# Two attention layers in a row: the transposes of a group's row maxima placed one step later

## The edit

TensorE's call of `turn()`, the transposes of the next group's maxima, stood at the end of the end step in which VectorE combines the maxima (`s == rows_from`). It now stands at the head of the next end step of the same layer, ahead of its row tile. In a paired slot, the other layer has a step of its own in between: by `PAIR_END`, (0,0) lies between (1,0) and (1,1), and (1,2) between (0,2) and (0,3). In the lone stage of layer 0 it stands behind that next step's matmuls, and there ScalarE's copy of the rows stands behind the exponential of the last bank tile, and not ahead of it. The turns of an image's first group (`first_end`) stay as they were.

```diff
--- before.py
+++ after.py
@@ -470,6 +470,9 @@
 
                 s = NC - PER + k
                 rows_from = T[layer] - PER
+                lone = layer == 0 and two_rows
+                if not lone and s == rows_from + 1 and g + 1 < NG:
+                    turn()
                 if s < rows_from and g + 1 < NG:
                     row_bank(b, g + 1, k, two_rows)
                 if s >= rows_from and g + 2 < NG:
@@ -490,7 +493,7 @@
                 weigh_tile(b, layer, g, s - late)
                 if late and s == T[layer] - 1:
                     weigh_tile(b, layer, g, s)
-                if s == rows_from and g + 1 < NG:
+                if lone and s == rows_from + 1 and g + 1 < NG:
                     turn()
 
             def turn_rows(layer, b, g, turn_seen, seen):
@@ -818,15 +821,17 @@
                 act.activation(acc_sb[layer][:, 0:ACC[layer]], acc_ps[layer][:, 0:ACC[layer]], ACT.Copy)\
                     .then_inc(acc_free[layer], 1)
 
-            def end_step(layer, b, g, k):
+            def end_step(layer, b, g, k, lone=False):
 
                 tile = NC - PER + k + 2
-                if g + 1 < NG and tile == T[layer] - 1:
+                if not lone and g + 1 < NG and tile == T[layer] - 1:
                     max_rows(b, layer, g + 1)
                 if tile < NC:
                     exp_tile(b, layer, g, tile)
                 elif tile < T[layer]:
                     exp_bank(b, g, tile - NC)
+                    if lone and g + 1 < NG and tile == T[0] - 1:
+                        max_rows(b, 0, g + 1)
                 elif g + 1 < NG:
                     exp_tile(b, layer, g + 1, tile - T[layer])
                 if g + 1 < NG and layer == 0 and tile == T[0]:
@@ -926,7 +931,7 @@
                 for t in range(2, NC - PER + 2):
                     exp_tile(b, layer, g, t)
                 for _, k in SOLO_END[layer]:
-                    end_step(layer, b, g, k)
+                    end_step(layer, b, g, k, layer == 0)
                 take_sums(b, layer, g)
                 if layer == 0 and g == NG - 1:
                     image_hi(b + 1, 0)
```

## The program it belongs to

```python
# layer 0: x is (8, 64, 64, 64)
f = einsum('bcn,bcm->bnm', theta_x, phi_x)
y = einsum('bnm,bcm->bcn', softmax(f, -1), g_x)
f1 = einsum('bcn,ck->bnk', phi_x, mb)
y1 = einsum('bnk,ck->bcn', softmax(f1 * inter ** -0.5, -1), mb)
x = conv1x1(y, W_w, W_b) + x + conv1x1(y1, Wz1_w, Wz1_b)
# layer 1
adj = softmax(einsum('bic,bcj->bij', g_x, xf), -1)     # g_x = xf transposed
x = transpose(einsum('bij,bjc->bic', adj, g_x @ weight)) + x
```

## Where the time went without the edit

| | before |
|---|---|
| median of 3 runs | 5462.27 us (5459.57 to 5468.29) |
| the profiled execution, its time | 5482.67 us |
| its span | 5480.9 us |
| TensorE matmul busy | 4918.6 us (90%) |
| VectorE busy | 4559.7 us (83%) |
| ScalarE busy | 3490.5 us (64%) |
| GpSimd busy | 3463.2 us (63%) |
| chain that ended last | TensorE 66%, VectorE 25%, ScalarE 3%, issue 3%, GpSimd 2% |
| granted TensorE clock, mean | 0.955 of full speed |

### Profiler output for the unedited kernel

How to read it: one execution, slowest core, us unless ns; L and a number is a source line. 1 busy time by engine, 2 the same in 40 slices (tenths; PEclk the granted TensorE clock), 3 DMA queues, 4 the chain that set the end, 5 groups by cost and what they waited for, 6 DMA issues and landing times.

```text
span 5480.9 us, 131423 instructions
## 1 busy us (share of the span) xinstructions
PE 4918.6 (90%) x54408; PEld 2978.1 (54%) x54408; DVE 4559.7 (83%) x7688; ACT 3490.5 (64%) x5313; POOL 3463.2 (63%) x3054
## 2 busy tenths in 40 slices
PE   5877999889998899978999789997999979999899
PEld 2443666546665466644666456663566535666466
DVE  7878999789986899878998789987899778997676
ACT  4666666666666666666666666666666666666555
POOL 4666666666666666666666666666666666666433
PEclk8988999989999899999999899998999989999999
DMA  0000000000000000000000000000000000000000
GB/s 21 11 7 1 8 7 7 5 4 7 7 7 5 4 8 6 7 5 4 9 7 8 2 4 9 7 7 3 4 9 7 7 3 3 4 3 5 3 4 5
DMA packets 17187, 34.25 MB, mean 6 GB/s; under 512 B 3600, under 2 KB 4304, under 8 KB 16592
## 3 DMA queue, kind: packets, MB, share of 16 engines
q1 hardware_dynamic: 16592, 25.85, 1.7%
HBM read 17.45 MB, written 8.39 MB: 5 GB/s over the span
## 4 chain that ended last, share of the span: by engine, by line
PE 66%; DVE 25%; ACT 3%; issue 3%; POOL 2%; SPq 0%; DMA 0%; DVEq 0%; ACTq 0%; POOLq 0%
PE acc_ps L409 17%; DVE max_part L1258 10%; PE row_ps L355 7%; PE col_ps L382 7%; PE col_ps L383 7%; PE row_ps L358 7%; PE row_ps L359 7%; PE col_ps L379 6%; DVE w_rest L1290 5%; PE acc_ps L414 2%; PE acc_ps L413 2%; POOL w_rest L1004 2%; DVE max_cols L1280 2%; DVE neg_max L1263 1%; ACT w_exp L793 1%
## 5 line engine op out<-in xcount | busy, mean ns | idle before, releaser
L1004 POOL TENSOR_TENSOR w_rest<-w_exp 128x512 f16<-128x512 f32 x2672 | 3059.0, 1158 | 1796.4 <-ACT w_exp L793 1762.0
L793 ACT ACTIVATE w_exp<-col_ps,scales 128x512 f32<-128x512 f32 x4096 | 2809.4, 687 | 1736.7 <-PE col_ps L383 1119.0
L1258 DVE TENSOR_REDUCE max_part<-row_ps 128x1 f32<-128x512 f32 x4096 | 2720.6, 684 | 738.1 <-PE row_ps L359 448.5
L409 PE MATMUL acc_ps<-v,w_exp 128*128 128x65 f16 (+1 forms) x14336 | 1725.9, 207 | 225.3 <-DVE w_rest L1290 158.8
L409 PE MATMUL acc_ps<-v,w_rest 128*128 128x65 f16 (+1 forms) x14336 | 1712.8, 207 | 0.0
L409 PEld LDWEIGHTS acc_ps<-v,w_exp 128*128 128x128 bf16 x14336 | 1248.1, 99 | 836.4 <-DVE w_rest L1290 265.2
L409 PEld LDWEIGHTS acc_ps<-v,w_rest 128*128 128x128 f16 x14336 | 1199.4, 99 | 443.4 <-issue 30.5
L1290 DVE TENSOR_TENSOR w_rest<-w_exp 128x512 f16<-128x512 f32 x1424 | 1189.3, 838 | 71.3 <-ACT w_exp L793 70.6
L355 PE MATMUL row_ps<-k,q 96*128 96x512 f16 x2048 | 822.8, 405 | 116.8 <-DVE max_part L1258 91.8
L382 PE MATMUL col_ps<-q1a,k1a 128*128 128x512 f16 x2048 | 789.8, 386 | 26.9 <-ACT w_exp L793 26.0
L379 PE MATMUL col_ps<-q,k 98*128 98x512 f16 x2048 | 805.4, 393 | 2.7 <-ACT w_exp L793 2.7
(11 more groups left out here) (157 smaller groups left out, 4719.9 us busy)
## 6 DMA issues: line engine op xcount, KB each, us to landing
x_sb<-x_dram SPq DMA_DIRECT2D x128, 128.0 KB, 2.8
out_dram<-out_sb SPq DMA_DIRECT2D x64, 128.0 KB, 2.4
w_stat<-wstat_dram SPq DMA_DIRECT2D x1, 192.0 KB, 2.5
w_proj<-weights_dram SPq DMA_DIRECT2D x1, 144.0 KB, 2.5
bank<-bank_dram SPq DMA_DIRECT2D x1, 128.0 KB, 2.1
g_bias<-g_bias_dram SPq DMA_DIRECT2D x1, 64.0 KB, 2.2
ident<-ident_dram SPq DMA_DIRECT2D x1, 64.0 KB, 2.2
w_out<-out_w_dram SPq DMA_DIRECT2D x1, 32.0 KB, 2.2
```

The costliest lines, as they stand in the source:

```text
L409: mm = pe.matmul(at, part, values, start=opens, stop=last, skip_group_check=True)
L793: act.activation(w_exp[layer][:, t % PER, :], col_bank_of(layer, t, two_cols(b, layer, g)), ACT.Exp, scale=by).then_inc(exp_ready[layer], 1)
L1004: pool.tensor_tensor(w_rest[layer][:, c, :], w_exp[layer][:, c, :], upper(exp_upper[layer], c, 0, GROUP), ALU.subtract)\
L1258: v.tensor_reduce(max_part[layer][:, i, kt:kt + 1], row_bank_of(layer, i, two), AX_X, ALU.max)\
```

## Expected

VectorE was taken as pace-setter at each group's end, with TensorE waiting for it. Gains of 29, 0, 4 and 4 us sum to 37 us, less 5 for split waits: 5462 - 32 = 5430 us, range 5414 to 5453 us.

## Timing with the edit

Change in run time: -0.3%.

| | before | changed kernel | ratio, 95% interval |
|---|---|---|---|
| first comparison, 11 runs each | 5469.88 us (5458.18 to 5482.36) | 5453.38 us (5449.16 to 5455.6) | 0.997 [0.9961, 0.9979] |
| second comparison, 15 and 6 runs | 5474.65 us (5458.42 to 5496.45) | 5447.65 us (5442.3 to 5449.92) | 0.9942 [0.9925, 0.9959] |

The change made the kernel faster by 0.3%, 16 us, in the first comparison, where 32 us were forecast. The second comparison gave 27 us. The kernel before spreads over 24 to 38 us from run to run, the changed one over 6 to 8. The profiled execution of the changed kernel took 5450.08 us, its span is 5448.3 us; the one of before (5482.67 us) lay at the slow end of its spread, so the 32.6 us between the two spans (5480.9 and 5448.3) are more than the typical gain.

The account below looks back on a forecast made before the run.

Parts of the forecast that it names:

- Paired slots: First layer's transposes in paired slots: 0.70 us of TensorE wait covered whole by the other layer's step, 42 turns, 29 us.
- Second layer's transposes: They move behind a first-layer step too, where the sample has no wait: gain 0.
- Lone non-local stage: Wait of 2.73 us, filled by a step of 1.07 us; half counted, 7 x 0.5 = 4 us gain.
- Merged slots: Seven merged slots at an image's start: a turn waits about as long as in paired slots, some 4 us gain.
- Taken off: 5 us subtracted from the 37 us sum, for waits coming back at the splits that stand next on VectorE.
- The way to the other side: ScalarE's late maxima copy delays the next group's column matmuls: 0.4 us more in 49 slots, 5482 us; chance of slower 0.05.

## Review

### Why the prediction was wrong, though the gain it named is there

The main cause of the measured 16 us: the first layer's transposes no longer wait in the paired slots, which gives 32 us, and the second layer's transposes, moved in the same edit, cost some 24 us of it in the last paired slot of six images. With that one turn put back and all else kept, the kernel took 5425.33 us, 28 us under the changed kernel's 5453.38 (22 us under its 5447.65 in the second comparison, 24 us by the traced spans).

The prediction's steps, one by one:

- *Paired slots, 0.70 us of wait covered whole in 42 turns, 29 us.* Right, a little low: a paired slot went from 74.00 to 73.23 us, 0.77 x 42 = 32 us. In the changed kernel's timeline VectorE goes on to the other layer's row tile without the 0.53 us of idle time that stood there, as argued.
- *Second layer's transposes, "where the sample has no wait: 0".* This is the step that failed. The sample was an ordinary paired slot. In the last slot of an image pair VectorE has some twenty small steps for the next image's scales, a dozen of them ahead of the maxima, and TensorE waits 2.85 us there. The move put a first-layer step ahead of this wait, which became 3.18 us, and behind it the granted clock stood at the lower level for 20.5 us at five of six images and for 3.4 us at one; before, it was 3.4 us at four and some 13.6 us at two. The stretch from the last load of an image to the first of the next, which holds this slot and the merged ones, grew from 229.8 to 233.6 us in the mean. This one move alone, made in the kernel before, made it slower: 1.0051 [1.0034, 1.0068] of its time. With some twenty small VectorE steps of the changed kernel moved behind these maxima, the wait and the fall of the clock right behind it are gone, and the kernel took 5393.53 us.
- *Lone non-local stage, 7 x 0.5 = 4 us.* Right in size by the waits: the traces show 7.5 us less wait and 2.1 us of it back behind ScalarE's copy. The times don't settle it: with this stage as before and all else as in the changed kernel it took 5457.78 us, 4.4 us more than the changed kernel in one comparison and 10.1 us more than in the other.
- *Merged slots, 4 us.* Near in size by the waits, with another releaser: there the first layer's transposes waited for ScalarE's copy of the second layer's maxima out of the bank that both share, and this wait fell from 7.0 to 2.3 us. The time doesn't show it apart: with the last slot's turn put back, the five stretches between the images' loads average 229.6 us, against 229.8 before, while the clock scatters them from 227.0 to 234.9 us.
- *Taken off, 5 us for waits for splits.* TensorE's waits for VectorE's splits went from 158.8 to 162.0 us, 3 us; those for GpSimd's fell from 63.8 to 61.0 us.
- *The way to the other side, a late copy of the maxima by ScalarE.* It shows only in the lone stage, with 2.1 us; it was not this but the clock that took the gain back.

The row for the merged slots, of the kernel before and then of the changed one (us in total, times, longest us):

```profile
PE turn_ps L434 <- ACT q1b L810: 7.0, 7, 1.0
```

```profile
PE turn_ps L434 <- ACT q1b L813: 2.3, 5, 0.6
```

The two traces can be followed place by place (before less changed): 32.3 us in the 42 paired slots; 8.4 us in two paired slots of the kernel before that were 4.2 us longer each (72.88 against 68.69 us between loads) by a fall of the clock; 11.3 us ahead of the paired slots, of which 5 are the waits of the lone stage and the rest isn't separated; -19.2 us in the five stretches; nothing in the rest, which holds the sixth such place. The last two are less than the 24 us, as two of the six places had a long fall of the clock in the kernel before too. That is the 32.6 us between the spans. The trace of before was 12.8 us above that kernel's median, the other 3.3 us under its own, which leaves the 16.5 us. Why the second comparison gave 27 us isn't settled; nor is why the kernel with the turn put back is 45 to 54 us faster than the one before, where the forecast's terms gave 32.

The small growth of the wait has a cause of its own that the trace shows. VectorE's timeline in the changed kernel, the same step in the kernel before and, under them, GpSimd's timeline in the changed one:

```profile
3007.62 0.96 DVE L1135 TENSOR_SCALAR pow_dn<-bound 128x6 uint32<-128x6 uint32 x1
```

```profile
3033.53 0.17 DVE L1130 TENSOR_SCALAR pow_dn<-bound 128x6 uint32<-128x6 uint32 x1
```

```profile
3006.52 2.04 POOL L1009 TENSOR_TENSOR w_rest<-w_exp 128x512 f16<-128x512 f32 x2 [0.77 <-ACT w_exp L796]
```

A step on 128 x 6 elements took 0.96 us, where the same step took 0.17 us in the kernel before, and it ended (3008.58) with GpSimd's second split (3008.56). In the kernel before, GpSimd had one split here, from 3032.43 to 3033.47, and none beside this step; in the changed kernel the earlier first-layer step gave it the next one sooner. The Trainium skill (SBUF — State Buffer, "Who interferes with whom") says that `tensor_scalar` can run in a mode of VectorE that uses the port pair shared with GpSimd, and that the one that issues later is then blocked for the whole instruction. The trace agrees, with the 0.79 us; in which mode the step ran, it doesn't show.

Shown is that the clock's fall right behind these transposes goes with the wait, and that the place of the one turn changes for how long it is low (105.9 us over the six places of the changed kernel, 30.7 us with the turn put back). Not shown is whether the order of the steps or the 0.33 us more of wait does this, nor why the same kernel has short falls at some images and long ones at others. Nor is it shown by what rule the clock stayed low for 20 us: TensorE was busy for 3.3 to 5.0 us of each 5 us meanwhile. The Trainium skill (TensorE: Matmul & The Clock Gate, "What's actually happening") says that the throttled state is the default and that activity releases it. The traces agree in that a time at the lower clock follows the wait, and show that it can last 20.5 us with TensorE that busy.

### What to carry to other kernels

Where an edit moves the same call in several stages, cost it in the stage with the longest wait at that call, not in a typical one: the longest wait in its row (2.9 us, where the sampled slot had none) was the sign here. A wait of TensorE has a second price, the clock after it, so look at the granted clock in the stretches behind each long wait, before and after, and at every place where it occurs: one image of the kernel before showed 3.4 us at the lower clock, another 13.6 us. And take a long wait away before tuning around it: moving some twenty small VectorE steps brought 60 us in the changed kernel, more than the change itself. The two gains don't add up: the small steps moved alone brought 0.3%, the transposes moved alone 0.3 to 0.6%, both together 1.4%.

### What the runs showed of the hardware that was not expected

- In the changed kernel's trace TensorE's clock was at its lower level for 20.5 us behind a wait of 3.18 us at five of six images, and for 3.4 us at one. In that of the kernel before, with a wait of 2.85 us at the same place of the program, it was low for 3.4 us at four (at one of them only 12 us later) and for some 13.6 us at two.
- A kernel's time scatters with the clock's falls. Of 15 executions of the kernel before, the slowest (5496.45 us) had a mean granted clock of 0.952, the fastest (5458.42 us) of 0.961. That kernel spread over 5458 to 5496 us; the changed kernel, where five of six images fall in the same way, over 5442 to 5456 us. The mean granted clock of the faster kernel was the lower one, 0.953 against 0.955.
- A VectorE step on 128 x 6 elements takes 0.17 us alone and 0.96 us beside a GpSimd split.
